# Two pairs of exponential tiles per cross chunk added by the DMA queue, and one tile in place of three summed by TensorE

### Which function is being tuned?

```python
# B, T = 2, 1024; keys of the context 2048; 16 heads of D = 32
att = jnp.einsum('bhqd,bhkd->bhqk', q, k) * scale
att = jnp.where(causal[None, None], att, -jnp.inf)
y = jnp.einsum('bhqk,bhkd->bhqd', jax.nn.softmax(att, axis=-1), v)
attc = jnp.einsum('bhqd,bhkd->bhqk', qc, kc) * scale
y = y + jnp.einsum('bhqk,bhkd->bhqd', jax.nn.softmax(attc, axis=-1), vc)
...
# second layer, cross attention on the same context
scores = jnp.einsum('bhqd,bhkd->bhqk', qh, kh) * scale
attn = jax.nn.softmax(scores, axis=-1)
out = jnp.einsum('bhqk,bhkd->bhqd', attn, vh)
```

### What was edited?

In each cross chunk tile 2 is added onto tile 3, and tile 5 onto tile 6, by an accumulating DMA from SBUF to SBUF that GpSimd issues once TensorE has read the later tile; VectorE adds the sums (tiles 3 and 6) eight steps after their own, behind the adds of tiles 11 and 14. TensorE sums tile 10 in place of 5, 9 and 13. The four tiles of the pairs have slots of their own, the ring of the others is 7 deep in place of 8, and two of the slots lie in the query buffer in the first stage. The buffer of the spread reciprocals is dropped, and the denominators' buffer used for it.

```diff
-PE_SUMS = (5, 9, 13)
+PE_SUMS = (10,)
+PAIRS = ((2, 3), (5, 6))
+PAIR_LATER = 8
...
+                    if not seg.causal and m in [a for a, _ in PAIRS]:
+                        adder = "moved"
+                    if not seg.causal and m in [b for _, b in PAIRS]:
+                        adder = "late"
...
+        late_at = {t + PAIR_LATER: t for t in range(S) if steps[t][5] == "late"}
...
+        for t in range(S):
+            if steps[t][5] in ("moved", "late"):
+                k = depth + 2 * pair_of(t) + (steps[t][5] == "late")
+            else:
+                k, in_ring = in_ring % depth, in_ring + 1
+            slot.append(k)
+            before.append(holder.get(k))
+            holder[k] = t
...
-        rcp = s.sb("rcp", [P, CH], F32)
...
                 def denominators(c, cols):
...
-                        pe.wait_ge(add_done, 2 * added(chunks[c][3] - 1))
+                        pe.wait_ge(add_done, 2 * max(turn[t] for t in range(chunks[c][2], chunks[c][3]) if t in turn))
...
-                    if pair == 0 and i >= depth:
-                        before = i - depth
-                        act.wait_ge(pv_done, before + 1 + (HALF_LATER if steps[before][5] == "pe" else 0))
-                        if steps[before][5] != "pe":
-                            act.wait_ge(add_done, 2 * consumed(before))
+                    if pair == 0 and before[i] is not None:
+                        old = before[i]
+                        act.wait_ge(pv_done, old + 1 + (HALF_LATER if steps[old][5] == "pe" else 0))
+                        if steps[old][5] == "moved":
+                            act.wait_ge(paired[pair_of(old)], 16 * pairs_upto(old))
+                        elif steps[old][5] != "pe":
+                            act.wait_ge(add_done, 2 * consumed(old))
...
+            @block.gpsimd
+            def _(pool):
+                for t in range(S):
+                    if steps[t][5] == "late":
+                        first, second = PAIRS[pair_of(t)]
+                        pool.wait_ge(pv_done, t + 1)
+                        pool.dma_start(out=exps(t), in_=exps(t - second + first), accum_op=ALU.add).then_inc(paired[pair_of(t)], 16)
...
+                    if steps[i][5] == "late":
+                        dve.wait_ge(paired[pair_of(i)], 16 * pairs_upto(i))
...
                 def turn_denominators(c):
 
                     dve.wait_ge(den_done, c + 1)
+                    if c:
+                        dve.wait_ge(fin_done, c)
                     dve.transpose(den[:], pden[:]).then_inc(den_read, 1)
...
                 for i in range(S):
                     if steps[i][5] == "dve":
                         add(i)
+                    if i in late_at:
+                        add(late_at[i])
                     at(i)
```

More of the change, by code:

```diff
@@ L759, in load_shifts, with attention @@
         sp.dma_start(self.q[SROW:SK], self.source[3].rearrange("g b h (c n) -> (g b) c h n", n=CH)[bass.ds(n, 1)]).then_inc(self.first_loaded, 16)
-def attention(nc, name, const, scr, units, slots, depth):
+def attention(nc, name, const, scr, units, slots, depth, spare=()):
     with Stage(nc, name) as s:
@@ L789, in attention @@
         unit = lambda c: units[chunks[c][0]][0]
-        added = lambda i: sum(x[5] == "dve" for x in steps[:i + 1])
         opened = lambda c: steps[chunks[c][2] + 1][3] > 0
@@ L801, in attention @@
                     sums_at.setdefault(t + half * HALF_LATER, []).append((t, cols))
-        pt = s.sb("pt", [P, depth, HPG, CH], F32)
+        late_at = {t + PAIR_LATER: t for t in range(S) if steps[t][5] == "late"}
+        turn = {}
+        for t in range(S):
+            if steps[t][5] == "dve":
+                turn[t] = len(turn) + 1
+            if t in late_at:
+                turn[late_at[t]] = len(turn) + 1
+        pair_of = lambda t: [t - chunks[steps[t][1]][2] in p for p in PAIRS].index(True)
+        pairs_upto = lambda t: sum(not unit(x).causal for x in range(steps[t][1] + 1))
+        slot, before, holder, in_ring = [], [], {}, 0
+        for t in range(S):
[6 more added lines that the diff above has]
+            holder[k] = t
+        own = depth + 2 * len(PAIRS) - len(spare)
+        pt = s.sb("pt", [P, own, HPG, CH], F32)
         acc = s.sb("acc", [P, 2, HPG, CH], F32)
@@ L819, in attention @@
         stored = [s.sem(f"stored{k}") for k in range(slots // QC)]
+        paired = [s.sem(f"paired{k}") for k in range(len(PAIRS))]
         def exps(i):
-            return pt[:, i % depth]
+            return pt[:, slot[i]] if slot[i] < own else spare[slot[i] - own]
         def consumed(i):
-            return added(i + (steps[i][5] == "none"))
+            return turn[i + (steps[i][5] == "none")]
         def schedule(events):
@@ L1026, in add @@
                         dve.wait_ge(exp_done, 2 * i + pair + 1)
-                        if added(i) > 1:
-                            dve.wait_ge(add_done, 2 * (added(i) - 2) + pair + 1)
+                        if turn[i] > 1:
+                            dve.wait_ge(add_done, 2 * (turn[i] - 2) + pair + 1)
                         dve.tensor_tensor(a[:, heads, cut:CH], other[:, heads, cut:CH], p[:, heads, cut:CH], ALU.add).then_inc(add_done, 1)
@@ L1042, in spread @@
                     dve.wait_ge(inv_done, c + 1)
-                    dve.transpose(rcp[:].rearrange("p (k r) -> p k r", r=BLOCK),
+                    dve.transpose(den[:].rearrange("p (k r) -> p k r", r=BLOCK),
                                   inv[:].unsqueeze(2).to_broadcast([P, CH // BLOCK, BLOCK])).then_inc(rcp_done, 1)
@@ L1050, in finish @@
                     dst = t_out[:, (outs(c) - 1) % slots, :] if unit(c).final else y_self[:, chunks[c][1], :]
-                    dve.tensor_tensor(dst, o[:, c % 2, :], rcp[:], ALU.mult).then_inc(fin_done, 1)
+                    dve.tensor_tensor(dst, o[:, c % 2, :], den[:], ALU.mult).then_inc(fin_done, 1)
                 def whole(c):
@@ L1874, in two_layers @@
             exact_shifts(nc, "exa1", const, scr, TC, ctx0, False, 1)
-            attention(nc, "att0", const, scr, [(seg, n) for n in range(HG * B) for seg in (segments[n % 2], segments[2])], 2, 8)
+            attention(nc, "att0", const, scr, [(seg, n) for n in range(HG * B) for seg in (segments[n % 2], segments[2])], 2, 7,
+                      [q2[:, k, :].rearrange("p (h n) -> p h n", h=HPG) for k in range(2)])
         clear_semaphores(nc)
@@ L1882, in two_layers @@
             exact_shifts(nc, "exa2", const, scr, TC, ctx1, False, 2)
-            attention(nc, "att1", const, scr, [(segments[n % 2], n) for n in range(HG * B)], 4, 8)
+            attention(nc, "att1", const, scr, [(segments[n % 2], n) for n in range(HG * B)], 4, 7)
         quantised_product(nc, io, scr, const, out)
```

### What does the profiler show before the change?

The page is one execution under the profiler, slowest core; times in us unless marked ns, Lnnn a source line. Parts: engine busy times, 40 slices in busy tenths (PEclk is TensorE's granted clock), DMA queues, the critical chain, the costliest instruction groups (busy, mean ns, idle before and its releaser), DMA issues. The chain is left out here.

```text
span 2328.5 us, 51373 instructions
## 1 busy us (share of the span) xinstructions
PE 2081.5 (89%) x22236; PEld 903.0 (39%) x22236; DVE 1632.4 (70%) x1962; ACT 1394.2 (60%) x1649; POOL 243.4 (10%) x256
## 2 busy tenths in 40 slices
PE   6996999499999999999679999999399999999775
PEld 3443444143443444443234444444134333333242
DVE  4555544399999999999553333331389999999797
ACT  3222322299999999999441303031199999999621
POOL 2232222000000000000021111110000000000033
PEclk9998999699999999999789999999799999999897
DMA  4556432524034134222241202000323232220141
GB/s 162 199 190 205 143 109 91 140 57 106 26 83 106 39 70 106 53 56 47 87 122 64 73 1 73 1 20 18 97 61 70 70 70 70 70 61 11 66 139 73
DMA packets 158158, 192.16 MB, mean 83 GB/s; under 512 B 17528, under 2 KB 120192, under 8 KB 156896
## 3 DMA queue, kind: packets, MB, share of 16 engines
q1 hardware_dynamic: 157920, 188.76, 28.8%
HBM read 117.15 MB, written 71.50 MB: 81 GB/s over the span
## 5 line engine op out<-in xcount | busy, mean ns | idle before, releaser
L1002 ACT ACTIVATE att_pt<-att_sc 128x1024 f32<-128x1024 f32 (+1 forms) x1216 | 1098.0, 1042 | 30.4 <-PE att_sc L909 20.4
L1029 DVE TENSOR_TENSOR att_acc<-att_acc,att_pt 128x1024 f32<-128x1024 f32 (+3 forms) x816 | 893.8, 1156 | 16.4 <-ACT att_pt L1002 16.3
L905 PE MATMUL att_sc<-keys_ctx_q,keys_ctx_k 97*32 97x512 f16 x8192 | 547.9, 382 | 48.9 <-DMA keys_ctx_q<-M 42.9
L923 PE MATMUL att_po<-att_pt,keys_ctx_v 128*32 128x512 f32 x4096 | 529.0, 592 | 0.0
L905 PEld LDWEIGHTS att_sc<-keys_ctx_q,keys_ctx_k 97*32 97x32 f16 x8192 | 211.3, 96 | 494.9 <-issue 270.6
L923 PEld LDWEIGHTS att_po<-att_pt,keys_ctx_v 128*32 128x32 f32 x4096 | 123.5, 110 | 100.7 <-issue 0.8
L1029 DVE TENSOR_TENSOR att_acc<-att_pt 128x1024 f32<-128x1024 f32 (+1 forms) x96 | 108.9, 1176 | 74.5 <-ACT att_pt L1002 74.5
L934 PE MATMUL att_pden<-att_pt,const_ones 128*32 128x256 f32 x1600 | 125.0, 388 | 0.0
L1490 DVE TENSOR_TENSOR ffn_htl<-ffn_h,ffn_hth 128x512 f16<-128x512 f32 x64 | 48.5, 766 | 100.8 <-POOL ffn_hth L1421 100.8
L1495 DVE SCALAR_TENSOR_TENSOR ffn_tmp<-ffn_main,ffn_b 128x512 f32<-128x512 f32 x16 | 11.1, 691 | 130.1 <-PE ffn_main L162 130.1
L160 PE MATMUL ffn_main<-ffn_w2h,ffn_hth 128*128 128x512 f16 x256 | 97.7, 382 | 2.0 <-DVE ffn_htl L1490 2.0
(11 more groups left out here) (223 smaller groups left out, 2685.8 us busy)
## 6 DMA issues: line engine op xcount, KB each, us to landing
VC<-ctx_v SPq DMA_DIRECT2D x16, 1024.0 KB, 4.2
keys_ctx_v<-VC SPq DMA_DIRECT2D x16, 1024.0 KB
keys_ctx_k<-KH SPq DMA_DIRECT2D x32, 384.0 KB, 9.3
KH<-ctx_kh SPq DMA_DIRECT2D x16, 512.0 KB, 3.0
KL<-ctx_kl SPq DMA_DIRECT2D x16, 512.0 KB, 4.0
keys_ctx_q<-QH SPq DMA_DIRECT2D x64, 128.0 KB, 9.8
ffn_w<-in_L_ffn_W_dram SPq DMA_DIRECT2D x8, 1024.0 KB, 5.6
keys_ctx_k<-KL SPq DMA_DIRECT2D x16, 384.0 KB, 9.3
```

Of the source, the lines that this page charges most:

```text
L905: mm = pe.matmul(sc[keys, 2 * (u % SLOTS) + h, cut:CH], seg.k[:, kt // TT, head, kt % TT * P + band * D:kt % TT * P + (band + 1) * D], seg ...
L923: mm = pe.matmul(po[part, cut:CH], seg.v[:, kt, part], exps(i)[:, h, cut:CH], start=first, stop=last, skip_group_check=True)
L1002: act.activation(exps(i)[:, 2 * pair:2 * pair + 2, cut:CH], sc[:, 2 * (u % SLOTS):2 * (u % SLOTS) + 2, cut:CH], ACT.Exp, scale=EXP_SCALE). ...
L1029: dve.tensor_tensor(a[:, heads, cut:CH], other[:, heads, cut:CH], p[:, heads, cut:CH], ALU.add).then_inc(add_done, 1)
```

### How long did it take before?

| | before |
|---|---|
| median of 3 runs, us | 2327.9 |
| profiled execution, us | 2330.18 |
| its span, us | 2328.5 |
| PE busy | 2081.5 us, 89% |
| DVE busy | 1632.4 us, 70% |
| ACT busy | 1394.2 us, 60% |
| POOL busy | 243.4 us, 10% |
| mean granted TensorE clock | 0.952 |
| exponentials, L1002 ACT | x1216, 1098.0 us |
| adds into the accumulator, L1029 DVE | x816, 893.8 us |
| sums of tiles by TensorE, L934 PE | x1600, 125.0 us |

### What did the forecast say?

PE, ACT and DVE were all taken as nearly full; DVE's later adds would stop PE, stretching 32 cross chunks from 31.33 to 33.1 to 33.7 us, 57 to 77 us in all: 2390 us, range 2350 to 2435.

### What happened to the run time?

Slower: a run takes 6.6% more time than it did.

The kernel after takes 2480.74 us (median of 4 runs, 2478.87 to 2481.07), the kernel before 2326.83 us in the same comparison: ratio 1.066, 95% interval 1.0645 to 1.0676. It is 154 us slower, about 4.8 us for each of the 32 cross chunks. All of it lies in the two attention stages: in the profiled executions the first, from ScalarE's first exponentials to its last copy into att_yh, takes 747.5 us in place of 683.8 (1205.25 - 457.76 and 1141.02 - 457.23), and the second 592.2 us in place of 506.0 (2349.01 - 1756.85 and 2198.12 - 1692.08). The forecast of 2390 us had the direction and missed the size; the time lies above its range.

What follows compares the result with a forecast made beforehand.

Steps and rivals of the forecast that it cites:

- the chunks had no room: Cross chunks: PE 199.80, ACT 195.87, DVE 192.47 busy of 200 us; even without any new wait the gain is small.
- the possible gain: Opposite case: buffers absorb DVE's backlog, ACT runs without gaps, 32 cross chunks save 0.6 us each: 2308 us; over 0.5% faster 0.09.
- VectorE has as many adds as before: Cross chunks: still 12 adds, but 10 instead of 7 from tile 7 on, 23.8 us; PE stands for 2.4 us.
- the next chunk's tile 7 comes 9.3 to 9.9 us behind the denominators: Cross chunks in steady state: tile 7 follows the denominators by that time, so a chunk lasts 33.1 to 33.7 us, not 31.33.
- the DMAs would be in time: Added 1 MB DMAs: about 11 us until DVE wants tile 3, enough even at half the plain rate (4.2 us).
- The first term: Later place of DVE's adds in cross chunks: longer chunks cost 57 to 77 us over 32 of them.
- The third: Added DMAs landing late: if they are not in time, the kernel gets slower still; no size given.

### Why was the prediction right about the direction and wrong about the size?

The main cause is the order of VectorE's adds. With the accumulating DMAs left out (so that two tiles per chunk are missing from the sums) and everything else of the change kept the kernel takes 2463.3 us; with the same 12 adds per chunk, but those of tiles 3 and 6 in their own steps instead of eight steps later, it takes 2300.7 us. 162.6 us hang on the place of two adds out of twelve, more than the 154 us that the change cost.

- That the chunks had no room, so that the change could gain little: right, with the gain put somewhat low. ScalarE's own work was put at about 31 us per chunk and the possible gain at 0.6 us per chunk, 2308 us in all. With the adds well placed and no DMAs the chunk lasts 30.33 us in place of 31.33 and the kernel takes 2300.7 us; ScalarE is then busy 200.00 of 200 us.
- That VectorE has as many adds as before, ten of them from tile 7 on, 23.8 us long, and that TensorE would stop for it: right. In the trace after the change VectorE starts tile 7's add at 2026.35 and TensorE's next denominators begin at 2050.32, 24.0 us later. TensorE stands 132.8 us in all ahead of its denominators, against 1.3 us before.
- That the next chunk's tile 7 comes 9.3 to 9.9 us behind the denominators, so that a chunk lasts 33.1 to 33.7 us: this is the step that failed. It took the matmuls behind the stop at the speed of the kernel before. Measured, the tile came 11.85 us behind (2014.50 to 2026.35; 11.02 us in the chunk after it), and the chunk lasted 35.8 us. TensorE's granted clock was 1.00 in that stage before, and 0.50 (1.2 GHz) in the 4 us behind a stop of 4.85 us; eight matmuls of the values took 1.93 us in place of 1.03, and ScalarE got new scores 3.7 us behind the denominators. With 3.23 us of matmuls on zero weights put into each stop, the clock behind a covered one was 1.00, ScalarE started 1.97 us behind the denominators, tile 7 came after 9.66 us, and, with the DMAs left out as well, a chunk of the second stage lasted 33.64 us, as forecast.
- That the DMAs would be in time even at half the rate of a plain one, which landed in 4.2 us: half right. Their median was 8.9 us, about half rate, but the slowest took 16.9 us, and VectorE waited six times, 14.4 us in all. The one that it waited for at 2074.09 was issued while the next unit's keys and values were being loaded; that the loads delayed it was not tested. The DMAs cost 17.5 us (2480.7 against 2463.3 us without them); with three sums by TensorE 13.7 us (2354.4 against 2340.7 us).

The sum, from medians: order of the adds with the clock held 85.5 us (2411.8 without the DMAs and with the stops filled, against 2326.3 us before); the clock's fall in the stops 51.5 us (2463.3 against 2411.8); the DMAs 17.5 us. Together 154.5 us, against 154 us measured. The first term was forecast as 57 to 77 us. Between the profiled executions it is 79 us, 39.5 us in the first attention stage and 39.7 us in the second, about 2.5 us per cross chunk where 1.8 to 2.4 us were forecast; the other 6 us are how far the two profiled executions lie from the medians of their runs. It is a net term: with the adds in their own steps the kernel was 26 us below the kernel before, so with the clock held the place of two adds is worth 111 us (2411.8 against 2300.7), which with the clock's 51.5 us makes up the 162.6 us. The second term was missing altogether: without it the time would have been about 2429 us, an estimate from the medians (2480.7 - 51.5), inside the range. The changed kernel with its stops filled took 2437.2 us, with some stops not covered. The third was named as a danger without a price.

The four groups of eight matmuls per chunk that TensorE was spared did not show in the changed kernel: what they left free, TensorE spent waiting for VectorE's last add.

### What carries over to other kernels?

When work is deferred to give a transfer time to land, count what stands in the queue between the first late input and the one who waits at the end, not the sum per round: twelve adds per chunk fitted with eight of them from tile 7 on, and did not fit with ten. Price a new stop of TensorE with the slower restart behind it; here the clock was 1.00 in the stage in which TensorE did not stop, and matmul times read there did not hold behind a stop (1.93 us in place of 1.03). And give a transfer the slack of its slowest landing (here 16.9 us), not that of its median (8.9 us). Of the kernels with complete sums none came below the kernel before; the best, with three tile sums by TensorE, took 2354.4 us.

### What did the runs show of the hardware that was not expected?

- More work made the kernel faster: 112 small matmuls (3.23 us) in each stop of TensorE took 43.5 us off the kernel with the DMAs and 51.5 us off the one without. Behind a remaining gap of 1.20 us the granted clock was 1.00; behind gaps of 3.40 and 4.85 us it was 0.57 and 0.50.
- An accumulating transfer of 1 MB from SBUF to SBUF landed in 6.9 to 16.9 us (median 8.9); a plain one of the same size from SBUF to HBM, in an earlier stage, landed in 4.2 us. GpSimd spent 0.86 us on issuing each. The page after gives the queues' shares of the 16 DMA engines:

```profile
q1 hardware_dynamic: 157920, 188.76, 27.1%
q0 software_dynamic: 9216, 67.11, 13.3%
```

Per MB that is 4.9 us of all sixteen for the accumulating ones (0.133 x 2479.3 / 67.11) and 3.6 us for the rest (0.271 x 2479.3 / 188.76), so a megabyte added cost the engines about 1.4 times one of the rest, which is a mix of small and large packets. The Trainium skill (DMA: Bandwidth & Descriptors, section "SWDGE vs HWDGE vs iDMA") says that accumulating in a transfer is tied to GpSimd's software queue; the trace agrees as far as it goes, with all 67.11 MB of them in the software queue.
